# A second spill tile in the input projection, and two of eight quantization groups floored on ScalarE

### What is the reference?

```python
# first part, x already normalised once
xn = (x - mu) / jnp.sqrt(var + 1e-05) * ln_g + ln_b
xz = xn @ W_in.T + b_in                       # 1024 -> 2048
x_proj, z = jnp.split(xz, 2, axis=-1)
z = jax.nn.silu(z)
...
y = (x_mean @ W_C.T + D_skip * x_proj) * z
y = y @ W_out.T + b_out + residual

# second part
def act_quant(x):
    scale = 127.0 / jnp.clip(jnp.max(jnp.abs(x), axis=-1, keepdims=True), 1e-05)
    return jnp.clip(jnp.round(x * scale), -128, 127) / scale
def weight_quant(w):
    scale = 1.0 / jnp.clip(jnp.mean(jnp.abs(w)), 1e-05)
    return jnp.clip(jnp.round(w * scale), -1, 1) / scale
h = bit_linear(x, w1)                         # 1024 -> 4096
h = jax.nn.silu(depthwise_conv1d(h, conv_w, conv_b))
h = bit_linear(h, w2)                         # 4096 -> 1024
```

### What does the change do?

In the projection, blocks alternate between two output tiles (`a_st`, and `a_big` for odd blocks). The matmuls of a block wait for the last epilogue operation of the block before instead of its spill; the epilogue waits for the spill of two blocks before; the low-weight loads wait for the second pass of two blocks before.

In the quantization of h, groups 2 and 5 are taken out of the `floor_sub` loop and done after it, each in two halves of 128x512, by `floor_tri_act`: GpSimd multiplies two channel blocks into a buffer in `a_xtm`, ScalarE computes two chains of nine Abs activations with a bias from a column of `t_colw`, and VectorE joins them in five operations. A half's product waits for the half before to be finished. One scratch of the x quantization moves within `a_xtm`.

```diff
--- before.py
+++ after.py
@@ -306,20 +306,19 @@
             toks.append(vtt(out_sl, u_sl, b_sl, ALU.subtract, after=[t4], eng=eng))
         return toks
 
-    def floor_tri_act(out_sl, u_sl, sA, sB, after, final=-127.0):
+    def floor_tri_act(out_sl, raw_sl, sA, sB, after):
         cb = lambda i: colw[:, 24 + i:25 + i]
-        a = act(sA, u_sl, AF.Abs, bias=cb(8), after=after)
+        a = act(sA, raw_sl, AF.Abs, bias=cb(7), after=after)
         for i in range(8):
             a = act(sA, sA, AF.Abs, bias=cb(i), after=[a])
-        b = act(sB, u_sl, AF.Abs, bias=cb(9), after=after)
+        b = act(sB, raw_sl, AF.Abs, bias=cb(10), after=after)
         for i in range(8):
             b = act(sB, sB, AF.Abs, bias=cb(i), after=[b])
         c_ = vts(sB, sB, 0.25, None, ALU.is_ge, after=[b])
         w = vtt(sB, sA, sB, ALU.mult, after=[a, c_])
         e = vts(sA, sA, 0.5, None, ALU.add, after=[w])
         f = vstt(sA, sB, -2.0, sA, ALU.mult, ALU.add, after=[e])
-        return [act_f := vstt(out_sl, u_sl, final, sA, ALU.add, ALU.subtract,
-                              after=[f])]
+        return [vstt(out_sl, raw_sl, 0.5, sA, ALU.add, ALU.subtract, after=[f])]
 
     tiny = sb_tiny.ap()
     colw = sb_colw.ap()
@@ -675,11 +674,14 @@
     ph2 = P.bar()
 
     spl = []
+    pi1_last = [[], []]
+    prev_eps = []
+    prev_spl = [[], []]
     for m in range(16):
         half = m % 2
         lo_lds = [P.dma(sb_wr.ap()[:, half * 1024 + k * 128: half * 1024 + (k + 1) * 128],
                         capd(s_wlo, (k * 128) * 2 * D + m * 128, [[2048, 128], [1, 128]]),
-                        after=ph2 + spl[-2:]) for k in range(KD)]
+                        after=ph2 + pi1_last[half], tag=f"wlo{half}") for k in range(KD)]
         mms = []
         for pi in range(3):
             for k in range(KD):
@@ -694,32 +696,38 @@
                     mms.append(mmo(ps[n].ap()[:, 0:wn],
                                    stat, mv.ap()[:, k * TSPL + c0: k * TSPL + c0 + wn],
                                    (pi == 0 and k == 0), (pi == 2 and k == KD - 1),
-                                   after=ph2 + dep + mms[-1:] + spl[-1:]))
+                                   after=ph2 + dep + mms[-1:] + prev_eps[-1:]))
+            if pi == 1:
+                pi1_last[half] = mms[-1:]
         wg = vcopy(vc(VC["t0"]), ps[4].ap()[:, 410:411], after=mms)
         wb = vcopy(vc(VC["t1"]), ps[4].ap()[:, 411:412], after=mms + [wg])
         bcol = vc(VC["binx"] + m) if m < 8 else vc(VC["binz"] + (m - 8))
         wb2 = vtt(vc(VC["t1"]), vc(VC["t1"]), bcol, ALU.add, after=[wb])
+        stile = sb_st.ap() if m % 2 == 0 else bigf
         eps_ = []
         for n, (c0, wn) in enumerate(AT):
             we = min(wn, 2050 - c0)
-            e1 = vtt(sb_st.ap()[:, c0:c0 + we], ps[n].ap()[:, 0:we],
-                     sb_st2.ap()[:, c0:c0 + we], ALU.mult, after=mms + [baf, wb2])
-            e2 = vstt(sb_st.ap()[:, c0:c0 + we], sb_xtm.ap()[:, c0:c0 + we], vc(VC["t0"]),
-                      sb_st.ap()[:, c0:c0 + we], ALU.mult, ALU.add, after=[e1, bbf])
+            e1 = vtt(stile[:, c0:c0 + we], ps[n].ap()[:, 0:we],
+                     sb_st2.ap()[:, c0:c0 + we], ALU.mult,
+                     after=mms + [baf, wb2] + prev_spl[m % 2])
+            e2 = vstt(stile[:, c0:c0 + we], sb_xtm.ap()[:, c0:c0 + we], vc(VC["t0"]),
+                      stile[:, c0:c0 + we], ALU.mult, ALU.add, after=[e1, bbf])
             if m < 8:
-                e3 = vts(sb_st.ap()[:, c0:c0 + we], sb_st.ap()[:, c0:c0 + we],
+                e3 = vts(stile[:, c0:c0 + we], stile[:, c0:c0 + we],
                          vc(VC["t1"]), None, ALU.add, after=[e2])
             else:
-                e3 = act(sb_st.ap()[:, c0:c0 + we], sb_st.ap()[:, c0:c0 + we], AF.Silu,
+                e3 = act(stile[:, c0:c0 + we], stile[:, c0:c0 + we], AF.Silu,
                          bias=vc(VC["t1"]), after=[e2])
             eps_.append(e3)
+        prev_eps = eps_[-1:]
         dst = s_xp2 if m < 8 else s_sz
         ro = (m % 8) * 128
         spl.append(P.dma(capd(dst, ro * TLOC, [[TLOC, 128], [1, 2050]]),
-                         sb_st.ap()[:, 0:2050], after=eps_))
+                         stile[:, 0:2050], after=eps_, tag=f"spl{m % 2}"))
         if dbg:
             spl.append(P.dma(capd(g["xz"], m * 128 * TLOC, [[TLOC, 128], [1, TLOC]]),
-                             sb_st.ap()[:, 0:TLOC], after=eps_ + spl[-1:]))
+                             stile[:, 0:TLOC], after=eps_ + spl[-1:]))
+        prev_spl[m % 2] = spl[-1:]
     bpj_t = []
     for n, (c0, wn) in enumerate(AT):
         mms = []
@@ -1025,7 +1033,7 @@
 
     wq1 = quant_weight(d_w1, DH, D, VC["sw1"], VC["sw1i"], ph6)
     ph6b = P.bar()
-    _fb = [-64.0, -32.0, -16.0, -8.0, -4.0, -2.0, -1.0, -0.5, -128.0, -128.25]
+    _fb = [-64.0, -32.0, -16.0, -8.0, -4.0, -2.0, -1.0, -0.5, -128.0, -128.25, -0.75]
     fbm = []
     for i, v in enumerate(_fb):
         fbm.append(P.op(V, lambda e, c=colw[:, 24 + i:25 + i], vv=v: e.memset(c, vv),
@@ -1035,6 +1043,7 @@
     hq_d, hq_g = [], []
     hq_par = [[], []]
     hq_act = []
+    ACTGQ = (2, 5)
     xtmf = sb_xtm.ap()
     prev_uts, prev_rr2, prev_he, prev_spill = [], [], [], []
     for fi in range(8):
@@ -1073,9 +1082,9 @@
                 a_ = xhf[:, j * 258:j * 258 + 258]
                 b_ = xhf[:, (j + lvl // 2) * 258:(j + lvl // 2) * 258 + 258]
                 if first3:
-                    m1 = vtt(xtmf[:, 1040:1298], a_, b_, ALU.max, after=tr1[-2:])
+                    m1 = vtt(xtmf[:, 1810:2068], a_, b_, ALU.max, after=tr1[-2:])
                     m2 = vtt(b_, a_, b_, ALU.min, after=[m1])
-                    tr1.append(vstt(a_, b_, -1.0, xtmf[:, 1040:1298],
+                    tr1.append(vstt(a_, b_, -1.0, xtmf[:, 1810:2068],
                                     ALU.mult, ALU.max, after=[m2]))
                 else:
                     tr1.append(vtt(a_, a_, b_, ALU.max, after=tr1[-2:]))
@@ -1186,8 +1195,12 @@
         rr2 = cols_to_row(126, 2, R_R2, fi * 2, [z7, rk2])
         bk2 = bcast_read(sb_bt.ap()[:, 0:256], R_K2, to, 256, after=[rk2, rr2])
         hq_fl = []
+        dvi = 0
         for gq in range(KH // 4):
-            pa = gq % 2
+            if gq in ACTGQ:
+                continue
+            pa = dvi % 2
+            dvi += 1
             uo = 4128 + pa * 1024
             ug = []
             for j in range(4):
@@ -1200,23 +1213,28 @@
             hq_g.append(ug[-1])
             w1b = vts(xhf[:, uo:uo + 1024], xhf[:, uo:uo + 1024],
                       127.5, None, ALU.add, after=ug)
-            if False:
-                f1 = floor_tri_act(bigb[:, gq * 1024:gq * 1024 + 512],
-                                   xhf[:, uo:uo + 512],
-                                   sb_st2.ap()[:, 1040:1552], sb_st2.ap()[:, 1552:2064],
-                                   [w1b] + hq_act[-1:])
-                f2 = floor_tri_act(bigb[:, gq * 1024 + 512:gq * 1024 + 1024],
-                                   xhf[:, uo + 512:uo + 1024],
-                                   sb_st2.ap()[:, 1040:1552], sb_st2.ap()[:, 1552:2064],
-                                   [w1b] + f1)
-                hq_act = f2
-                fl = f1 + f2
-            else:
-                fl = floor_sub(bigb[:, gq * 1024:gq * 1024 + 1024],
-                               xhf[:, uo:uo + 1024],
-                               xhf[:, 6176:7200], xhf[:, 7200:8224], [w1b])
+            fl = floor_sub(bigb[:, gq * 1024:gq * 1024 + 1024],
+                           xhf[:, uo:uo + 1024],
+                           xhf[:, 6176:7200], xhf[:, 7200:8224], [w1b])
             hq_par[pa] = [fl[-1]]
             hq_fl.append((gq, fl[-1]))
+        for gq in ACTGQ:
+            fls = []
+            for hh in range(2):
+                raws = []
+                for j in range(2):
+                    mh = gq * 4 + hh * 2 + j
+                    raws.append(vtt(xtmf[:, 1040 + j * 256:1040 + j * 256 + 256],
+                                    xlf[:, mh * 256:mh * 256 + 256],
+                                    sb_bt.ap()[:, 0:256], ALU.mult,
+                                    after=[bk2] + hq_act[-1:] + tr2[-1:],
+                                    eng="gpsimd"))
+                hq_act = floor_tri_act(
+                    bigb[:, gq * 1024 + hh * 512:gq * 1024 + hh * 512 + 512],
+                    xtmf[:, 1040:1552],
+                    sb_st2.ap()[:, 1040:1552], sb_st2.ap()[:, 1552:2064], raws)
+                fls += hq_act
+            hq_fl.append((gq, fls[-1]))
         for gq, ftok in hq_fl:
             hq_d.append(P.dma(capd(s_hq, gq * 4 * 128 * TOWN + fi * 256,
                                    [[TOWN, 128], [128 * TOWN, 4], [1, 256]]),
```

### What does the profiler show before the change?

One profiled execution on the slowest core, in us unless ns is written; L12 is line 12 of the kernel. 1 busy time (PEld: TensorE's weight loads), 2 busy tenths in 40 slices (PEclk: granted clock), 3 DMA queues, 4 the chain that ended last, 5 costly groups with the idle time before them and its releaser, 6 DMA issues.

```text
span 9228.4 us, 47111 instructions; the slowest of 8 cores (9173.1 to 9228.4 us)
## 1 busy us (share of the span) xinstructions
PE 2926.4 (32%) x12120; PEld 1446.7 (16%) x12144; DVE 3487.4 (38%) x6318; ACT 859.7 (9%) x1765; POOL 438.2 (5%) x452
## 2 busy tenths in 40 slices
PE   3545454112556635444132210102011020103464
PEld 1131212100123333222110110101001010101121
DVE  0111011111112122333344658576675757654212
ACT  0111111111100012000100100101011010110000
POOL 0000000000000000000000111020110101100000
PEclk9955555555567755666555665656556565655686
DMA  1010101101000011111210000000000000031112
GB/s 31 29 42 32 37 30 35 33 28 35 28 34 35 33 44 27 32 32 32 84 46 30 6 12 13 4 17 6 12 6 12 15 8 12 1 109 46 58 41 61
DMA packets 184909, 283.14 MB, mean 31 GB/s; under 512 B 76689, under 2 KB 139371, under 8 KB 180229
## 3 DMA queue, kind: packets, MB, share of 16 engines
q1 hardware_dynamic: 179528, 263.35, 9.2%
q0 software_dynamic: 5120, 16.78, 0.6%
HBM read 223.21 MB, written 55.10 MB: 30 GB/s over the span
## 4 chain that ended last, share of the span: by engine, by line
DVE 36%; PE 28%; DMA 15%; issue 11%; ACT 5%; SPq 2%; DVEq 1%; POOL 1%; ACTq 0%; POOLq 0%
PE ps L240 22%; DVE a_xh L261 7%; PE ps L243 6%; DVE a_xh L257 4%; DMA a_st<-s_logat 3%; DVE a_xh L249 3%; DVE a_w L249 2%; DVE a_st L261 2%; SPq L82 2%; DMA s_wlo<-a_wr 2%; DMA s_rows<-t_tiny 2%; ACT a_st L269 2%; DVE a_xl L249 2%; DVE a_w L246 2%; DVE a_xl L261 2%
## 5 line engine op out<-in xcount | busy, mean ns | idle before, releaser
L261 DVE SCALAR_TENSOR_TENSOR a_xh<-a_xh 128x1024 f32<-128x1024 f32 x512 | 663.8, 1297 | 54.6 <-DVE a_xh L257 1.8
L243 PE MATMUL ps<-c_id,a_xtm 128*128 128x128 f32 (+3 forms) x728 | 274.2, 443 | 754.2 <-DMA s_wlo<-a_wr 320.6
L240 PE MATMUL ps<-a_xh,a_w 128*128 128x512 bf16 (+2 forms) x1640 | 389.7, 400 | 330.4 <-DMA s_xp<-a_st 124.6
L240 PE MATMUL ps<-a_xtm,a_w 128*128 128x258 bf16 x2048 | 292.6, 288 | 617.8 <-DVE a_xtm L261 448.9
L243 PE MATMUL ps<-c_id,a_xh 128*128 128x128 f32 (+1 forms) x536 | 238.0, 444 | 658.6 <-DVE a_xh L249 391.5
L240 PE MATMUL ps<-a_st,c_o1f 128*1 128x256 f32 (+3 forms) x992 | 410.3, 529 | 92.3 <-DMA a_st<-s_x 47.5
L249 DVE TENSOR_TENSOR a_xl<-ps,a_xh 128x256 bf16<-128x256 f32 (+1 forms) x264 | 110.0, 417 | 864.1 <-ACT a_xh L269 864.1
L257 DVE TENSOR_SCALAR a_xh<-a_xh 128x1024 f32<-128x1024 f32 x512 | 394.7, 771 | 55.8 <-DVE a_xh L261 1.4
L243 PE MATMUL ps<-c_id,t_tiny 2*128 2x2 f32 (+6 forms) x54 | 12.4, 232 | 1254.9 <-DMA t_tiny<-s_rows 1252.5
L249 POOL TENSOR_TENSOR a_xh<-a_xl,t_bt 128x256 f32<-128x256 f32 x256 | 298.7, 1195 | 2122.6 <-DMA t_bt<-s_rows 1381.2
L240 PE MATMUL ps<-t_bt,a_st 128*128 128x16 f32 x1024 | 228.2, 374 | 325.7 <-ACT a_st L269 325.7
(11 more groups left out here) (176 smaller groups left out, 4433.0 us busy)
## 6 DMA issues: line engine op xcount, KB each, us to landing
a_st<-s_logat SPq DMA_DIRECT2D x64, 512.0 KB, 3.9
a_xh<-w SPq DMA_DIRECT2D x64, 512.0 KB, 3.5
a_xh<-w SPq DMA_DIRECT2D x16, 2048.0 KB, 8.0
a_xtm<-xp SPq DMA_DIRECT2D x48, 512.0 KB, 4.6
s_hq<-a_big POOLq DMA_DIRECT2D x64, 256.0 KB, 3.2
a_xh<-s_hq SPq DMA_DIRECT2D x128, 128.0 KB, 3.0
a_st<-s_x SPq DMA_DIRECT2D x64, 129.0 KB, 3.3
s_xp<-a_st SPq DMA_DIRECT2D x8, 1025.0 KB, 5.3
```

The source lines that it names most:

```text
L240: e.matmul(o, l, r, start=s1, stop=s2), after=after)
L243: return P.op(T, lambda e, o=out, i=in_, d=ident: e.transpose(o, i, d), after=after)
L261: e.scalar_tensor_tensor(o, x, s, y, op0=p0, op1=p1), after=after)
```

### How long did it take before?

| | us |
|---|---|
| median of 3 executions | 9225.3 |
| lowest, highest | 9198.44, 9243.4 |
| the profiled execution, its own time | 9229.97 |
| its span, slowest core / fastest core | 9228.4 / 9173.1 |
| VectorE busy | 3487.4 (38%) |
| TensorE matmuls busy | 2926.4 (32%) |
| ScalarE busy | 859.7 (9%) |
| GpSimd busy | 438.2 (5%) |

### What was expected?

The prediction took matmuls, epilogue and spill landing to bound projection blocks, and VectorE the quantization of h. From 9225 us, -80 us in the projection and +210 us in the strips gave +130 us: 9355 us, between 9270 and 9430.

### What happened to the run time?

Slower: a run takes 1.8% more time than it did.

The changed kernel takes 9371.5 us (median of 10 executions, 9346.1 to 9419.3) against 9205.7 us for the kernel before in the same sessions: ratio 1.0175, 95% interval 1.0155 to 1.0195. It is slower by 166 us. (The quotient of the two medians themselves is 1.0180, within that interval.)

A forecast was written before the change was run, and what follows sets the result against it.

The forecast's parts named there:

- A half takes 19.7 us, of which 18 activations 13.9.: Quantization of h: one half-group through the single buffer: two products 2.3 us, 18 activations 13.9 us, five VectorE operations 3.3 us.
- +26 x 8 = +210 us: Quantization of h, per strip: 62 us exposed against 41 us removed, plus 5 us for statistics, times 8.
- The next strip's squares queue behind the activations; I charge 5 us.: Strip ends: squares that ran under the floors now come after the activations; 5 us charged of their statistics' 9.24 us.
- 5.3 us x 15 = -80 us: Input projection: spill landing and TensorE's restart vanish between blocks, 5.3 us each, -80 us; low-part loads stay hidden.
- The term put at nothing: Input projection: low-part loads, hidden under the first matmul pass, were to stay hidden.
- The way to the other side: Projection matmuls about 20.5 us a block (another -94 us), activation 0.55 us (tail +104 us): 9155 us; 3% for faster.

### Why was the prediction right?

The main cause of the +166 us is the order of the two groups moved to ScalarE, not their cost. VectorE stands idle for 3 x 16.09 us at the end of each of the eight strips while ScalarE works through half-groups one at a time, 387.6 us in all on each core. With the same operations on the same buffers, placed between the floors, this wait is gone and the kernel took 8962.7 us, 409 us less than the changed kernel's 9371.5.

- *Forecast 9355 us, between 9270 and 9430; measured 9371.5.* The direction and the mechanism came out as said. That the time came so near is in part luck: the forecast was +130 us from 9225.3, the measured change is +166 us from 9205.7, and the lower start hides 20 of the 36 us between them.
- *"A half takes 19.7 us, of which 18 activations 13.9."* Its terms, 2.3 us of products, 13.9 of activations and 3.3 of join, sum to 19.5 and not 19.7, which changes nothing behind them. Measured 19.44 us from one half's product to the next: 1.40 us of products, 14.35 of activations, 3.34 of join, and 0.35 between them. An activation took 0.72 us, as interpolated from 256 and 410 columns, with 0.09 us between two that depend on each other and not the 0.05 I had allowed. The product was priced from products that ran beside VectorE. The slips nearly cancel. The Trainium skill (ScalarE: Activation LUTs, "What ACT_TABLE_LOAD costs") gives an activation with a per-partition bias about 280 ns and 0.833 ns an element, which makes an estimate of 706 ns at 512 elements; the trace has 721 ns. The same page of the Trainium skill ("Table sets: the hidden batching unit") says that abs is in every table set, so the chains should bring no table load; the trace agrees, with 27 loads before and 27 after.
- *"+26 x 8 = +210 us": a strip pays 62 us of tail and 5 us of statistics and saves 41 us of VectorE.* In the first strip the tail took 61.7 us (three halves of 19.44 and the first half's join), the statistics 5.4, and VectorE was relieved of 39.6, together +27.4 us. The strips together took 215.7 us longer, and with the quantization half alone the kernel was slower by 205 us.
- *"The next strip's squares queue behind the activations; I charge 5 us."* VectorE waits 5.38 us for those statistics in the first strip and 5.4 to 6.5 us in the later ones of the slowest core, where it waited for nothing before. The 5 us were a choice and not derived, so that they fit is luck.
- *"5.3 us x 15 = -80 us" in the projection, with the loads of the low weights staying hidden.* This is the step that was mis-sized. The landing did leave the path, and at its price: TensorE's still times between the 16 blocks sum to 137.8 us on every core instead of 212 to 219, 77 us less. But with the projection's change alone the kernel was only 54 us faster (interval 41 to 67). The term put at nothing was the second one. The low weights now travel beside the spill and land 5.7 instead of 1.8 us after their issue on the slowest core, and TensorE waits for them for up to 17.4 us a core. In the kernel with the projection's change alone the matmuls of the 16 blocks took 374.9 to 378.3 us on the four cores that hardly waited and 388.0 to 395.8 us on the four that did. That the late landing makes this difference is the reading of one execution; no run issues the low weights ahead of the spill. The stage behind the projection, 1972.1 and 1976.5 us with the projection unchanged, took 1976.2 to 1990.1 us in the four kernels that changed it; whether the change costs anything there can't be told from scatter and stays open.
- *The way to the other side: an upper clock kept in the projection (20.5 us a block instead of 26.4, -94 us) and an activation of 0.55 us.* Neither came. The fastest block had 22.4 us of matmuls, and blocks of 22.4 to 24.1 us occur with the projection unchanged as well, so their 24.0 us in place of 26.4 on the slowest core is no effect of the change that these runs can show. The mean granted clock over the projection was 0.80 to 0.85 on the cores of the changed kernel, against 0.75 to 0.82 before and 0.81 to 0.82 in a second execution with the projection unchanged. An activation took 0.72 us, and without the shorter one the other side was out of reach.

With two sets of buffers and the halves still at the end, a strip is 24 us shorter and the kernel took 9185.6 us. So of the 52 us a strip between the changed kernel and the one with the halves between the floors, somewhat under half is the turn-taking on one set of buffers. The rest fits the late start with the squares that queue behind it: with two sets VectorE still waits 23.6 us for ScalarE and 5.2 us for the statistics in the first strip, and with the halves between the floors it waits for neither.

### What carries over to other kernels?

Work handed to an idle engine helped here only when its input was made early and its result was collected late. An engine keeps program order, so products, helper chain and final operations have to be placed between pieces of the bounding engine's work, not behind them. Price the exposed tail (product, chain and join, times the pieces that share a buffer) against what the bounding engine is relieved of; here 67 us, the statistics behind it included, stood against 40. And where the landing of a store leaves the path, look at which transfers are issued right behind it and how soon they are needed.

### What did the runs show of the hardware that was not expected?

- Transfers of low weights issued right behind a 1 MB spill landed after a median of 5.7 us (up to 9.7) on the slowest core of the changed kernel, against 1.8 us before, when the spill had already landed. In the same execution another core had 2.8 us and never waited.
- A chain of activations of 128x512 in which each waits for the one before repeats every 0.81 us for a duration of 0.72 us. Where the next one doesn't depend on the last (the start of the second chain), it began 0.1 us before the last had ended.
- The last 80 matmuls of a block took 14.0 us at a mean granted clock of 1.00 and 16.8 us at 0.81. With the projection unchanged, either occurred, on different cores and blocks of one execution.
- GpSimd's product of 128x256 took 0.70 us with VectorE idle (1.40 us for two) and about 1.2 us beside VectorE's floors. There the floors' own operations over 128x1024 went from 0.69 to 1.02 us (compare and scale) and from 1.23 to 1.56 us (subtract), in the kernel before as in the changed one.
